# Cross attention's final norm: sums of squares inside the pair loop, scaling and adding spread over the last batch

## What was changed

The sums of squares turn into a product whose stationary operand is a 128x128 part of the squares and whose moving operand has 2 columns, so a tile's 1,024 sums stand as 128 partitions x 8 elements. The sums of tiles 0 to 5 are made in the loop, that of tile t at the end of pair t + 1, and kept in `ss`; those of tile 6 amid the last batch, those of tile 7 behind it. One root, maximum and reciprocal serve tiles 0 to 6 (56 columns), one serves tile 7 (8 columns). A broadcast is now eight matmuls of 64 columns' weights against the identity. Scaling uses four buffers and four banks instead of two, GpSimd does the additions to X of tiles 0 to 6, and DVE's scalings and statistics start amid the last batch. What is computed stays the same.

```diff
-        ones2 = const_x[:, 0:32]
-        pick2 = const_x[:, 32:32 + P]
+        halves2 = const_x[:, 0:2]
...
-        root = ek[:, 0, 0:2, :]
-        scaled = ek[:, 0, 2:4, :]
+        scaled = ek[:, 0, :, :]
+        LATE = NT - 1
+        ss = sb("x_ss", [P, LATE, 2 * NN])
+        inv = sb("x_inv", [P, NT, NN, 2])
...
+        BC = (KB[1], QB[1], KB[0], QB[0])
...
# ScalarE
-                nc.scalar.activation(sq[:, t, :], y[:, t, :], ACT.Square).then_inc(s["sq_ready"], 1)
-
-            def root_of(i):
-                act.wait_ge(s["ss_full"], 4 * i + 4)
-                nc.scalar.activation(root[:, i, :], (KB[0], QB[0])[i][:, :], ACT.Sqrt).then_inc(s["ssroot_ready"], 1)
+                nc.scalar.activation(sq[:, 0, :], row(y[:, bass.ds(t, 1), :]), ACT.Square)\
+                    .then_inc(s["sq_ready"], 1)
+
+            def keep_sum(t):
+                act.wait_ge(s["ss_full"], t + 1)
+                copy(row(ss[:, bass.ds(t, 1), :]), YB[:, 0:2 * NN]).then_inc(s["ss_read"], 1)
...
+                    if not more:
+                        square(LATE - 1)
                     for k in range(4):
                         transposed(n, k, eT[:, k, :].rearrange("p (a b) -> p a b", b=P))
...
-                        for t in range(4):
-                            square(t)
-                        root_of(0)
+                        keep_sum(LATE - 1)
+                        act.wait_ge(s["ss_read"], LATE + 1)
+                        nc.scalar.activation(inv[:, 0:LATE].rearrange("p t k o -> p (t k o)"),
+                                             ss[:, :, :].rearrange("p t k -> p (t k)"), ACT.Sqrt)\
+                            .then_inc(s["ssroot_ready"], 1)
...
+                    if par and not first and not last:
+                        square(it - 1)
                     act.wait_ge(s["g_full"], n + 1)
                     copy(GT[:, :], GB[:, :]).then_inc(s["gt_ready"], 1)
...
                     if more:
                         q_exp(n + 1, 1 - par, 1)
+                    if par and not first and not last:
+                        keep_sum(it - 1)
...
-            for t in range(4, NT):
-                square(t)
-            root_of(1)
+            square(LATE)
+            act.wait_ge(s["ss_full"], NT)
+            nc.scalar.activation(inv[:, LATE].rearrange("p k o -> p (k o)"), YB[:, 0:2 * NN], ACT.Sqrt)\
+                .then_inc(s["ssroot_ready"], 1)
# GpSimd
+            for t in range(LATE):
+                pool.wait_ge(s["x_scaled"], t + 1)
+                nc.gpsimd.tensor_tensor(X[:, t, :], X[:, t, :], scaled[:, t % 4, :], ALU.add).then_inc(s["x_summed"], 1)
# VectorE
-            def inverse_norm(i):
+            def inverse_norm(i, lo, hi):
                 dve.wait_ge(s["ssroot_ready"], i + 1)
-                own.link(nc.vector.tensor_scalar(root[:, i, :], root[:, i, :], 1e-12, None, ALU.max))
-                nc.vector.reciprocal(root[:, i, :], root[:, i, :]).then_inc(s["rec_ready"], 1)
+                both = inv[:, lo:hi].rearrange("p t k o -> p (t k o)")
+                own.link(nc.vector.tensor_scalar(both, both, 1e-12, None, ALU.max))
+                nc.vector.reciprocal(both, both).then_inc(s["rec_ready"], 1)
+
+            def scale(t):
+                dve.wait_ge(s["bc_full"], t + 1)
+                if t >= 4:
+                    dve.wait_ge(s["x_summed"], t - 3)
+                nc.vector.scalar_tensor_tensor(scaled[:, t % 4, :], y[:, t, :], g8[:, :], BC[t % 4][:, :],
+                                               ALU.mult, ALU.mult).then_inc(s["x_scaled"], 1)
+
+            def statistics(t):
+                if t < LATE:
+                    dve.wait_ge(s["x_summed"], t + 1)
+                own.mark(layernorm_tile(nc, X, stats, t))
...
-                        inverse_norm(0)
+                        inverse_norm(0, 0, LATE)
+                        scale(0)
...
             body(NT - 1, False, True)
+            scale(1)
+            scale(2)
+            statistics(0)
             read_y(NT - 1)
-            for t in range(NT):
-                if t == 4:
-                    inverse_norm(1)
...
+            scale(3)
+            statistics(1)
+            scale(4)
+            statistics(2)
+            inverse_norm(1, LATE, NT)
+            for t in range(5, LATE):
+                scale(t)
+                statistics(t - 2)
+            scale(LATE)
+            statistics(LATE - 2)
+            dve.wait_ge(s["x_scaled"], NT)
+            own.link(nc.vector.tensor_tensor(X[:, LATE, :], X[:, LATE, :], scaled[:, LATE % 4, :], ALU.add))
+            statistics(LATE - 1)
+            statistics(LATE)
             own.wait()
# TensorE
                 pe.wait_ge(s["y_free"], it + 1)
+                pe.wait_ge(s["ss_read"], it + 1)
...
             def squares(t):
 
                 pe.wait_ge(s["sq_ready"], t + 1)
-                r = 32 * (t % 4)
-                nc.tensor.matmul((KB[0], QB[0])[t // 4][r:r + 32, :], ones2, sq[:, t, :],
-                                 start=True, stop=True).then_inc(s["ss_full"], 1)
+                for k in range(NN):
+                    ins = nc.tensor.matmul(YB[:, 2 * k:2 * k + 2], sq[:, 0, k * P:(k + 1) * P], halves2,
+                                           start=True, stop=True)
+                ins.then_inc(s["ss_full"], 1)
 
             def broadcast(t):
-                pe.wait_ge(s["rec_ready"], t // 4 + 1)
...
+                pe.wait_ge(s["rec_ready"], t // LATE + 1)
+                if t >= 4:
+                    pe.wait_ge(s["x_scaled"], t - 3)
+                for k in range(NN):
+                    for r in range(2):
+                        ins = nc.tensor.matmul(BC[t % 4][64 * r:64 * r + 64, k * P:(k + 1) * P],
+                                               inv[:, t, k, r:r + 1].to_broadcast([P, 64]), ident,
+                                               start=True, stop=True)
+                ins.then_inc(s["bc_full"], 1)
...
-                        for t in range(4):
-                            squares(t)
+                        squares(LATE - 1)
...
                     q_transposes(n, par, 0)
                     q_transposes(n, par, 1)
+                    if not more:
...
+                        broadcast(0)
...
                     ins.then_inc(s["m_full"], 1)
+                    if not more:
+                        broadcast(1)
                     q_transposes(n, par, 2)
                     q_transposes(n, par, 3)
+                    if par and not first and not last:
+                        squares(it - 1)
...
             body(NT - 1, False, True)
-            for t in range(4, NT - 1):
-                squares(t)
+            broadcast(2)
             out_pair(NT - 1)
-            for t in range(4):
-                broadcast(t)
-            squares(NT - 1)
-            for t in range(4, NT):
+            broadcast(3)
+            broadcast(4)
+            squares(LATE)
+            for t in range(5, NT):
                 broadcast(t)
```

More of the change, by code:

```diff
@@ L964, in cross_phase @@
                  "qrec_ready q_normed t_full t_free g_full gt_ready m_full mt_ready y_full y_free sq_ready "
-                 "ss_full rec_ready bc_full bc_free ssroot_ready const2").split()
+                 "ss_full rec_ready bc_full ssroot_ready const2 ss_read x_scaled x_summed").split()
         s = {n: sem("x_" + n) for n in names}
@@ L1003, in _ @@
             act.sem_inc(s["k_free"], 2)
+            act.sem_inc(s["ss_read"], 1)
             act.sem_inc(s["t_free"], 2)
@@ L1140, in _ @@
             dve.sem_inc(s["mt_ready"], 1)
-            dve.sem_inc(s["bc_free"], 2)
             def normed(t):
@@ L1371, in body @@
                     else:
-                        pe.wait_ge(s["const2"], 16)
-                        pe.wait_ge(s["k_free"], BATCH * JT + 2)
-                        pe.wait_ge(s["q_free"], BATCH * NN + 2)
-                        for t in range(4):
-                            squares(t)
+                        squares(LATE - 1)
                     if first and par == 0:
@@ L1391, in body @@
                     q_transposes(n, par, 1)
+                    if not more:
+                        pe.wait_ge(s["k_free"], BATCH * JT + 2)
+                        pe.wait_ge(s["q_free"], BATCH * NN + 2)
+                        broadcast(0)
                     pe.wait_ge(s["gt_ready"], n + 1)
@@ L1397, in body @@
                     ins.then_inc(s["m_full"], 1)
+                    if not more:
+                        broadcast(1)
                     q_transposes(n, par, 2)
                     q_transposes(n, par, 3)
+                    if par and not first and not last:
+                        squares(it - 1)
             body(0, True, False)
+            pe.wait_ge(s["const2"], 16)
             with pe.Fori(1, NT - 1) as it:
```

## The computation

```python
def _L0_xattn_ref(q, k, v, Wq, Wk, Wv, Wo, bo, g):     # q = layernorm(x); k = v = ctx
    qh = einsum('bcn,oc->bon', q, Wq).reshape(b, 8, 64, -1)
    kh = einsum('bcn,oc->bon', k, Wk).reshape(b, 8, 64, -1)
    vh = einsum('bcn,oc->bon', v, Wv).reshape(b, 8, 64, -1)
    qh = softmax(qh, axis=-2) * 64 ** -0.5
    kh = softmax(kh, axis=-1)
    context = einsum('bhdn,bhen->bhde', kh, vh)
    out = einsum('bhde,bhdn->bhen', context, qh).reshape(b, 512, -1)
    out = einsum('bcn,oc->bon', out, Wo) + bo[None, :, None]
    norm = maximum(sqrt(sum(out * out, axis=1, keepdims=True)), 1e-12)
    return out / norm * g * sqrt(64)

x = x + attention(layernorm(x), ...)
x = x + _L0_xattn_ref(layernorm(x), ctx, ctx, ...)
x = x + feed_forward(layernorm(x), ...)
```

## Where the time went without the edit

| What | Value |
|---|---|
| timed runs, median (lowest to highest) | 1647.64 us (1638.83 to 1648.28) |
| the profiled execution's own time | 1641.43 us |
| its span | 1639.6 us |
| TensorE (PE) busy | 1440.8 us, 88% |
| VectorE (DVE) busy | 1329.6 us, 81% |
| ScalarE (ACT) busy | 808.2 us, 49% |
| GpSimd (POOL) busy | 307.0 us, 19% |

### Profiler output for the unedited kernel

The page is one execution under the profiler, slowest core; times in us unless marked ns, Lnnn a source line. Parts: engine busy times, 40 slices in busy tenths (PEclk is TensorE's granted clock), DMA queues, the critical chain, the costliest instruction groups (busy, mean ns, idle before and its releaser), DMA issues. The chain is left out here.

```text
span 1639.6 us, 33282 instructions
## 1 busy us (share of the span) xinstructions
PE 1440.8 (88%) x13767; PEld 893.3 (54%) x13767; DVE 1329.6 (81%) x1900; ACT 808.2 (49%) x1315; POOL 307.0 (19%) x274
## 2 busy tenths in 40 slices
PE   4787999999999999999999997768988867997576
PEld 2556656656666666666566563334444426664233
DVE  5597987987987987987997885388998867776995
ACT  2555564564555555655655642167666726221221
POOL 2001210220220220220230221144434302121000
PEclk9999999999999999999999998979999979999698
DMA  5111311311211211220210200210111104000000
GB/s 167 43 43 41 107 38 32 107 40 39 99 48 37 93 56 28 90 66 16 93 56 16 78 23 18 64 29 23 48 43 38 29 20 153 0 0 0 7 20 26
DMA packets 82349, 80.95 MB, mean 49 GB/s; under 512 B 15728, under 2 KB 63600, under 8 KB 82224
## 3 DMA queue, kind: packets, MB, share of 16 engines
q1 hardware_dynamic: 72768, 54.29, 10.9%
q0 software_dynamic: 9312, 24.66, 4.8%
q10 hardware_dynamic: 144, 0.16, 0.1%
HBM read 66.45 MB, written 12.65 MB: 48 GB/s over the span
## 5 line engine op out<-in xcount | busy, mean ns | idle before, releaser
L724 PE MATMUL OB<-o,aT 128*128 128x512 f16 x1536 | 338.5, 381 | 12.6 <-DVE o L507 12.6
L724 PEld LDWEIGHTS OB<-o,aT 128*128 128x128 f16 x1536 | 149.9, 98 | 197.0 <-issue 11.1
L724 PE MATMUL PJ<-w,XT 128*128 128x128 f16 x3072 | 186.3, 222 | 6.2 <-ACT lk_swap L378 6.2
L724 PEld LDWEIGHTS PJ<-w,XT 128*128 128x128 f16 x3072 | 181.1, 99 | 15.6 <-ACT lk_swap L378 8.7
L724 PE MATMUL PJ<-XT,w 128*128 128x512 f16 x768 | 172.9, 382 | 1.3 <-ACT lv L378 0.7
L378 ACT ACTIVATE lv<-PJ 128x512 f16<-128x512 f32 x64 | 38.1, 596 | 199.7 <-PE PJ L724 199.7
L724 PEld LDWEIGHTS PJ<-XT,w 128*128 128x128 f16 x768 | 73.8, 98 | 86.8 <-issue 4.0
L367 POOL DMA_DIRECT2D scratch<-unit x22 | 12.7, 582 | 574.7 <-DVE unit L617 574.7
L1994 PE MATMUL f_YB<-wd_ffn,f_hT 128*128 128x512 f16 (+1 forms) x264 | 68.6, 426 | 22.4 <-DVE f_hT L1907 22.4
L1107 POOL TENSOR_TENSOR x_qs<-x_qs,x_qsum 128x1024 f32<-128x1024 f32 x32 | 60.9, 1902 | 140.2 <-DVE x_qsum L1180 140.2
L659 DVE TENSOR_REDUCE k_raw<-s_sb 128x16 f32<-128x1024 f32 x32 | 39.0, 1220 | 51.6 <-ACT s_sb L469 51.6
(11 more groups left out here) (263 smaller groups left out, 3043.3 us busy)
## 6 DMA issues: line engine op xcount, KB each, us to landing
w_raw<-w_q SPq DMA_DIRECT2D x32, 256.0 KB, 2.7
w_raw<-w_lv SPq DMA_DIRECT2D x32, 256.0 KB, 3.7
o_raw<-w_o SPq DMA_DIRECT2D x8, 1024.0 KB, 5.8
o_raw<-w_lo SPq DMA_DIRECT2D x8, 1024.0 KB, 9.0
scratch<-unit POOLq DMA_DIRECT2D x20, 256.0 KB, 2.8
p_down<-scratch_d SPq DMA_DIRECT2D x4, 688.0 KB, 7.6
X<-x SPq DMA_DIRECT2D x8, 256.0 KB, 7.2
kv_raw<-w_k SPq DMA_DIRECT2D x8, 256.0 KB, 4.2
```

Source lines behind the costliest of these rows:

```text
L724: last = nc.tensor.matmul(out, lhs(a), rhs(b), start=(n == 0), stop=(n == 3 * len(pairs) - 1))
```

## Measured

Faster: a run takes 0.62% less time than it did.

| What | Before | After |
|---|---|---|
| timed runs, median (lowest to highest) | 1646.12 us (1638.83 to 1648.28), 8 runs | 1633.65 us (1630.0 to 1635.02), 8 runs |
| the profiled execution | 1641.43 us | 1632.21 us |
| its span | 1639.6 us | 1630.3 us |

The ratio is 0.9938, with a 95% interval from 0.992 to 0.9957: 7 to 13 us less; the two medians lie 12.5 us apart. The runs of before fall into two clusters, 1638.8 to 1640.3 us and 1645.2 to 1648.3 us; the profiled execution lies near the lower one, so the two traces, 9.3 us apart, show less than the medians.

The account below looks back on a forecast made before the run. TensorE was taken to pace the loop where the new work lands, and VectorE's work to remain in the tail. Tail -13 us (2.5 + 11) and loop +5 us gave -8 us, from 1647.6 to about 1639 us, range 1629 to 1646.

Parts of the forecast that it names:

- the base: Whole kernel: the time before the change, taken as 1647.6 us, from which the forecast 8 us were subtracted.
- Behind the read of tile 7: From VectorE's read of the last output product to the last statistics: 22.2 us before, to shorten by 11 us.
- the 10 us of work that stays: VectorE in that stretch: five scalings, one addition, seven statistics and the read, 0.65 to 0.75 us each.
- In the last batch: Fewer sums of squares ahead; last output product and VectorE's read about 2.5 us sooner, after paying two broadcasts.
- The price forecast for a broadcast: TensorE in the tail: eight matmuls, about 1.1 us, as sixteen still smaller products took 2.0 us in all.
- In the loop: Per batch pair, four more weight loads of squares on TensorE and ScalarE's square: 0.9 us, six times, about 5 us.
- the square, booked in the same term: ScalarE in the loop: about 0.6 us, ahead of the copy that TensorE needs next.
- The way to a slower kernel: Loop pays 1.6 us a pair, broadcasts take twice as long, TensorE paces the tail, which gains only 6 us: 1651 us.

## Review

### Why the prediction was right, and where two terms were off

**The main cause.** The change gives because it takes work and waits from VectorE behind the last output product, and from TensorE ahead of it: from VectorE's read of the output product of tile 6 to the last statistics of cross attention the kernel needs 26.63 us instead of 42.20, 15.6 us less, 12.1 of them behind the read of the last output product, that of tile 7. It pays for that in the loop, 7.1 us over six pairs. With the six pairs' squares and sums left out of the loop, the loop fell back from 184.55 to 177.2 us and the tail stayed at 26.63 us: the two parts are separate, and their difference, 8.45 us, is most of the 9.3 us between the two profiled spans.

**The total.** Forecast were 1639 us (1629 to 1646), that is 8 us less, with 77% for a change within 1%. Measured were 1633.65 us and a ratio of 0.9938 [0.992, 0.9957], inside the range and 5.4 us below its middle. The parts were balanced rightly: added up they were to give -8.1 us, and in the two traces they give -8.45 us, both parts being larger than forecast. The step that failed is the base. The 8 us were taken off 1647.6 us, the median of three runs that lie 9.5 us apart, while the terms came from the trace of a run of 1641.43 us. Against the median of eight runs, 1646.12 us, the base was 1.5 us too high; and the medians lie 12.5 us apart where the profiled executions lie 9.2 us apart, because the median of before is 4.7 us above its profiled execution and that of after 1.4 us above its own.

The granted clock goes with this. In 40 further runs of the kernel before, 20 took 1643.9 to 1650.1 us at a mean granted clock of 0.945 to 0.948, and 20 took 1636.6 to 1643.1 us at 0.951 to 0.956; the profiled execution had 0.954. The eight runs of the kernel after all had 0.956 to 0.958. Set against 1638.83 and 1640.29 us, the two of the eight times of before that lie near its profiled execution, the change gives 5.9 us; against the median of the eight it gives 12.5 us. The forecast had no term for the clock of a whole execution, so that its 8 us lie between these two owes something to luck.

**Behind the read of tile 7, forecast -11 us, measured -12.1.** The prediction said that VectorE paces this stretch, and counted what stays on it. Both hold; its own numbers, 22.2 us less the 10 us of work that stays, make 12.2 us, and it booked 11. With a maximum and a reciprocal over 512 columns put back there, the stretch grew from 10.13 to 13.98 us and the kernel to 1638.5 us; with the additions put back from GpSimd to VectorE it grew to 12.43 us and the kernel to 1636.4 us. The third piece is VectorE's three scalings and one statistics now done sooner: put behind the last output product they lengthen the stretch to 12.62 us. That is 3.85 + 2.3 + 2.5 = 8.6 us. The rest, about 3.4 us, is idle time that went (0.29 and 2.16 us ahead of two scalings, where VectorE waited for broadcasts), and the two additions that had found room ahead of the read when they were put back on VectorE. The 2.16 us were partly a matter of TensorE's clock: TensorE had stood idle for 6.47 us and was granted 0.50 of its full clock when the late broadcasts came. Against the VectorE work that was taken away or done sooner, these waits are the smaller part.

**In the last batch, forecast -2.5 us, measured -3.5.** One reduction instead of seven stands ahead of the last output product. The price forecast for a broadcast (1.1 us, from matmuls of 64x64) was right: 1.09 us. But the prediction counted two broadcasts ahead of that product, and three stand there. The saving is larger than forecast by chance: before the change a stretch at half clock lay on the four reductions, which took 3.38 us (the granted clock was 0.90 from 1306 to 1312 us and 0.81 from 1312 to 1318 us), while the trace after has none in this batch. In three of the six variants of the kernel after one fell on the last batch's context product, which then took 3.54 us and more instead of 1.94; such a stretch made the last batch 1.65 us longer with the additions on VectorE. An estimate from that: some 1.6 of the 3.5 us are chance, and without them the last batch saves about 2 us, a little less than forecast.

**The overlap with the last batch is no gain of its own.** With the three broadcasts, three scalings and one statistics moved behind the last output product the kernel took 1633.9 us, the time of the kernel after: what VectorE gets done sooner (2.5 us) is paid by the last output product, which comes 2.4 us later for the broadcasts ahead of it (an estimate, with 1.7 us for a stretch at half clock taken off). The prediction had booked the two sides in different terms and so did not see it.

**In the loop, forecast +5 us, measured +7.1: the mis-sized term.** The work itself was sized well: 0.9 us a pair was forecast, and a pair in which TensorE kept its full clock takes 29.5 us instead of 28.6. The prediction took it that VectorE already waited on TensorE at this place. It read that off the sixth pair, the only one of the loop with such a wait before (0.64 us). After, VectorE's column maximum waits 0.68 to 0.73 us in each of the first five pairs and 1.46 us in the sixth, for matmuls that stand in TensorE's queue behind the sums' weight loads (0.97 us, for matmuls of two columns). With TensorE's sums alone in the loop these waits stayed, and an undisturbed pair took 29.44 us; with ScalarE's square alone the five pairs had no such wait. So nearly all of the cost is TensorE's part, and the square, booked in the same term, costs at most 0.1 us.

What the prediction left out is the granted clock. Before, four of six pairs had a stretch of about 3.4 us at half clock (1.5 us each, 5.9 us in all); after, three had one of about 6.8 us (2.5 us each, 7.4 us in all). The sum 6 x 0.94 + 7.4 - 5.9 is 7.1 us, what was measured. In the other three traces of the same loop six pairs had a short stretch, and the loop took 184.8 to 185.0 us.

**The way to a slower kernel** that the prediction named, 1651 us, did not come about: the work in the loop cost 0.94 us a pair and not 1.6, broadcasts took their 1.09 us and not twice that, and TensorE did not pace the tail.

**What stays open.** Why TensorE's clock falls at all in a loop that keeps it busy for 35.59 of 40 us, and why in four pairs before and in three, for twice as long, after, is not settled. In each pair TensorE stands idle once for 1.9 us, and the falls begin some 2 to 4 us behind the start of such a gap (1133.3 and 1136.8 us in the trace of before); but the pairs that keep their full clock have the same gap (1193.5 us). The pattern is not fixed by the kernel: the loop of after had three long stretches in one trace and six short ones in three others, and the kernel with ScalarE's square alone, profiled with six long ones at 1629.3 us, took 1624.9 us in another run, where the kernel without any of the work took 1625.05. Of the kernel before there is one trace, at 0.954 of the clock; in which phases its runs at 0.945 to 0.948 lose time, and whether it was the change that ended them, is not known either.

### What to carry to other kernels

Work moved out of a tail into a loop is paid there once per turn: count it at the length of its weight loads (0.97 us here), not of its columns, and look through several turns for the wait on that engine's queue which ends last, as one turn may be unlike the others. A reciprocal's time goes with the elements per partition (0.20 us for 8, 0.50 us for 56, 3.35 us for 512 in these traces), so a reduction that leaves 8 elements on each of 128 partitions is worth more than one that leaves 512 on a few. And compare parts of a loop by turns of the same granted clock: two turns of one loop differed by 2.5 us here, where the work under study cost 0.94 us. Take the base of a forecast and its terms from the same run, or say how far apart they are.

### What the runs showed that was not expected

A maximum over 128x8 elements took 0.85 us. It started at 1329.83 amid GpSimd's two additions and ended at 1330.68, when they did (1328.14 + 2.52 = 1330.66). With the additions on VectorE and GpSimd idle it took 0.15 us. With a wide maximum ahead of it the wait moved to that one (1.11 us, for 0.42 us in the kernel before, where GpSimd was idle), and the narrow one took 0.17. The Trainium skill, SBUF — State Buffer, section "SBUF: two separate sides", says that VectorE and GpSimd share a pair of ports as an exclusive lock, and that a VectorE operation in a 2-port mode and a GpSimd operation block each other for a whole instruction. The times agree with such a lock; that the maximum runs in a 2-port mode is not shown by these traces. VectorE's scalings, which read one operand from PSUM, and its statistics ran beside the additions at 0.73 and 0.69 us, as without them.

A stretch at half clock costs a pair less than its own length: 1.3 to 1.5 us for one of 3.4 us, 2.5 us for one of 6.8 us. It reaches VectorE at two places. In every disturbed pair the wait on ScalarE ahead of the sum of `x_qs` is 1.4 to 1.6 us, instead of 0.2 to 0.3 us in undisturbed ones; in the long ones of the kernel after VectorE also waits 1.2 to 1.3 us for TensorE's product in `x_GB`, as in its first pair:

```profile
1142.05 0.86 DVE L1278 TENSOR_TENSOR x_MT<-x_GB,x_krec 64x256 f32<-64x256 f32 x2 [1.31 <-PE x_GB L1432]
1144.48 1.22 DVE L1194 TENSOR_REDUCE x_qsum<-x_qs 128x16 f32<-128x1024 f32 x1 [1.57 <-ACT x_qs L1037]
```

The Trainium skill, TensorE: Matmul & The Clock Gate, section "What's actually happening", says that the array's clock has two states, 1.2 and 2.4 GHz, set by how busy TensorE has been. The rows show both; in the tail of before TensorE stood idle for 6.47 us and the clock was at 0.50 when its next matmuls came.
